# Reordering the work of two batch pairs: routers of batches 0 and 1 against the second half of the first FFN

### Which function is being tuned?

```python
# layer 0 attention: top-76 of each row of sim, from the context alone
sparse_mask = (sim >= top_k(sim, 76)[..., -1:])
A = sigmoid(sim) * sparse_mask;  A = (A + A.swapaxes(-1, -2)) * 0.5
x = x + tanh(g_xattn[0]) * ((1 - gamma) * layernorm(x) + gamma * A)
# layer 0 FFN: 4 experts, row n goes to expert n % 4
x = x + tanh(g_ffn[0]) * down(silu(gate(layernorm(x))) * up(layernorm(x)))
# layer 1 attention: the softmax itself is added
x = x + tanh(g_xattn[1]) * softmax(mask(scores(ctx) * layernorm(x)))
# layer 1 FFN: 64 experts of width 96, the 8 best of each row by softmax weight
x = x + tanh(g_ffn[1]) * moe(layernorm(x))
```

### Which lines change?

No size changes. The order of work on each engine does. The router of batches 0 and 1, which stood inside the second half of the first FFN, now comes before it on TensorE and ScalarE. On DVE, `add_layer0`, `masked_scores` and `add_softmax` of batches 0 and 1 come before `keep_top(3)`, and `choose_experts` and `place_rows` right behind it; `mix_adjacencies(3)`, and with it the second FFN half, comes after those. In that half DVE multiplies silu by up straight from PSUM, where ScalarE copied up to SBUF and GpSimd multiplied. GpSimd's inverse deviations are spread anew among its row writes. (`keep_top` also takes the rounds it runs as arguments, and all calls run all rounds.)

```diff
-            F_GATE[q], F_UP[q] = add_fill("gate", "act"), add_fill("up", "act")
+            F_GATE[q], F_UP[q] = add_fill("gate", "act"), add_fill("up", "act" if q < NE0 else "dve")
...
 # GpSimd
-            up_times_silu(0, range(NE0))
-            for n, b in ((1, 2), (1, 3), (2, 0), (2, 1)):
+            for q in range(NE0):
+                up_times_silu(q)
+            for n, b in ((1, 2), (2, 0), (2, 1), (3, 0), (3, 1)):
                 inverse_deviation(n, b)
-            up_times_silu(1, (0,))
-            inverse_deviation(3, 0)
-            up_times_silu(1, (1,))
-            inverse_deviation(3, 1)
-            up_times_silu(1, (2, 3))
...
-            place_rows(0, 0, 2)
+            place_rows(0, 0, 1)
+            inverse_deviation(1, 3)
+            place_rows(0, 1, PICKS)
+            place_rows(1, 0, 6)
             inverse_deviation(2, 2)
-            place_rows(0, 2, 4)
+            place_rows(1, 6, 8)
             inverse_deviation(2, 3)
-            place_rows(0, 4, 10)
+            place_rows(1, 8, 12)
             inverse_deviation(3, 2)
-            place_rows(0, 10, 13)
+            place_rows(1, 12, PICKS)
             inverse_deviation(3, 3)
-            place_rows(0, 13, PICKS)
-            place_rows(1, 0, PICKS)
             place_rows(2, 0, 8)
...
 # TensorE, behind expert_down0(NE0 - 1)
-            transpose_normed(F_XNT, xn, xn_ready, 2)
-            transpose_adj(3)
-            transpose_y0(0)
-            transpose_y0(1)
-            transpose_normed(F_XNT, xn, xn_ready, 3)
-            emptied(pe, F_XNT[3])
-            expert_gate_up0(NE0)
-            for q in range(NE0 + 1, 2 * NE0 - 1):
-                expert_gate_up0(q)
-                expert_down0(q - 1)
-            transpose_normed(F_XNT2, x_rows, x_rows_ready, 0)
-            transpose_normed(F_XNT2, x_rows, x_rows_ready, 1)
-            expert_gate_up0(2 * NE0 - 1)
-            pe.wait_ge(ld["router"], 16)
-            router_logits(0)
-            router_logits(1)
-            expert_down0(2 * NE0 - 2)
-            expert_down0(2 * NE0 - 1)
...
+            transpose_normed(F_XNT, xn, xn_ready, 2)
+            transpose_y0(0)
+            transpose_y0(1)
+            transpose_normed(F_XNT2, x_rows, x_rows_ready, 0)
+            transpose_normed(F_XNT2, x_rows, x_rows_ready, 1)
+            pe.wait_ge(ld["router"], 16)
+            router_logits(0)
+            router_logits(1)
             pe.wait_ge(consts_ready, 10)
             rank_rows(0)
             rank_rows(1)
+            transpose_adj(3)
+            transpose_normed(F_XNT, xn, xn_ready, 3)
+            emptied(pe, F_XNT[3])
+            expert_gate_up0(NE0)
+            for q in range(NE0 + 1, 2 * NE0):
+                expert_gate_up0(q)
+                expert_down0(q - 1)
+            expert_down0(2 * NE0 - 1)
             transpose_y0(2)
             transpose_y0(3)
-            transpose_normed(F_XNT2, x_rows, x_rows_ready, 2)
-            router_logits(2)
-            transpose_normed(F_XNT2, x_rows, x_rows_ready, 3)
-            rank_rows(2)
-            router_logits(3)
-            rank_rows(3)
+            for b in (2, 3):
+                transpose_normed(F_XNT2, x_rows, x_rows_ready, b)
+                router_logits(b)
+                rank_rows(b)
...
 # ScalarE
-                filled(F_UP[q])
-                act.copy(up0[:, q % 2], bank(F_UP[q])[:, 0:IC * TE]).then_inc(evac["act"], 1)
+                if q < NE0:
+                    filled(F_UP[q])
+                    act.copy(up0[:, q % 2], bank(F_UP[q])[:, 0:IC * TE]).then_inc(evac["act"], 1)
...
 # DVE
+            def up_times_silu(q):
+                filled(F_UP[q])
+                emptied(dve, F_GATE[q])
+                dve.wait_ge(bank_filled, F_DOWN[q - 2] + 1)
+                dve.tensor_tensor(h0_t[:, q % 2].rearrange("p i t -> p (i t)"), silu0[:, q % 2], bank(F_UP[q])[:, 0:IC * TE],
+                                  ALU.mult).then_inc(h0_ready, 1)
+                dve.wait_ge(h0_ready, q + 1)
+                dve.sem_inc(evac["dve"], 1)
...
-            keep_top(3)
-            mix_adjacencies(3)
-            statistics(1, 3)
+            dve.wait_ge(pen_ready, NT)
             for b in (0, 1):
                 add_layer0(b)
                 statistics(2, b)
-            dve.wait_ge(pen_ready, NT)
             emptied(dve, F_SCORE[B - 1])
             masked_scores(0)
             masked_scores(1)
             for b in (0, 1):
                 add_softmax(b)
                 statistics(3, b)
+            keep_top(3, 0, ROUNDS)
             choose_experts(0)
             choose_experts(1)
             place_rows(0)
             place_rows(1)
+            mix_adjacencies(3)
+            statistics(1, 3)
+            router_weights(0)
+            router_weights(1)
+            for q in range(NE0, 2 * NE0):
+                up_times_silu(q)
             for b in (2, 3):
                 add_layer0(b)
                 statistics(2, b)
...
-            choose_experts(2)
-            router_weights(0)
-            place_rows(2)
-            choose_experts(3)
-            router_weights(1)
-            place_rows(3)
+            for b in (2, 3):
+                choose_experts(b)
+                place_rows(b)
```

More of the change, by code:

```diff
@@ L281, in gated_layers_kernel @@
         F_XNT[2] = add_fill("xnt", "act")
+        F_YT[0], F_YT[1] = add_fill("yt", "dve"), add_fill("yt", "dve")
+        F_RANK = {}
+        F_XNT2[0], F_XNT2[1] = add_fill("xnt2", "act"), add_fill("xnt2", "act")
+        F_LOGIT[0], F_LOGIT[1] = add_fill("logit", "act"), add_fill("logit", "act")
+        F_RANK[0], F_RANK[1] = add_fill("rank", "dve"), add_fill("rank", "dve")
         F_ADJT[3] = add_fill("adjt", "dve")
-        F_YT[0], F_YT[1] = add_fill("yt", "dve"), add_fill("yt", "dve")
         F_XNT[3] = add_fill("xnt", "act")
         add_gate_up_fills(NE0)
-        for q in range(NE0 + 1, 2 * NE0 - 1):
+        for q in range(NE0 + 1, 2 * NE0):
             add_gate_up_fills(q)
             add_down_fill(q - 1)
[L289 to L292, removed]
         add_down_fill(2 * NE0 - 1)
-        F_RANK = {}
-        F_RANK[0], F_RANK[1] = add_fill("rank", "dve"), add_fill("rank", "dve")
         F_YT[2], F_YT[3] = add_fill("yt", "dve"), add_fill("yt", "dve")
         F_XNT2[2], F_LOGIT[2] = add_fill("xnt2", "act"), add_fill("logit", "act")
-        F_XNT2[3] = add_fill("xnt2", "act")
         F_RANK[2] = add_fill("rank", "dve")
-        F_LOGIT[3] = add_fill("logit", "act")
+        F_XNT2[3], F_LOGIT[3] = add_fill("xnt2", "act"), add_fill("logit", "act")
         F_RANK[3] = add_fill("rank", "dve")
@@ L312, in bank @@
             return psum[:, i % N_BANKS, :]
-        LAYERNORMS = ((0, None), (1, 0), (1, 1), (1, 2), (1, 3), (2, 0), (2, 1), (3, 0), (3, 1), (2, 2), (2, 3), (3, 2), (3, 3))
+        LAYERNORMS = ((0, None), (1, 0), (1, 1), (1, 2), (2, 0), (2, 1), (3, 0), (3, 1), (1, 3), (2, 2), (2, 3), (3, 2), (3, 3))
         def layernorm_count(n, b):
@@ L477, in inverse_deviation @@
                 pool.tensor_tensor(shift[:, n, tiles], neg_mean[:, n, tiles], rstd[:, n, tiles], ALU.mult).then_inc(shift_ready, 1)
[L479 to L486, removed]
+            def up_times_silu(q):
+                emptied(pool, F_UP[q])
+                if q >= 2:
+                    pool.wait_ge(bank_filled, F_DOWN[q - 2] + 1)
+                pool.tensor_tensor(h0_t[:, q % 2].rearrange("p i t -> p (i t)"), silu0[:, q % 2], up0[:, q % 2],
+                                   ALU.mult).then_inc(h0_ready, 1)
             inverse_deviation(0, None)
@@ L924, in _ @@
             act.preload_act_table(ACT.Exp)
-            for b in (2, 3):
-                normalise(1, b)
-                evacuate_xnt(F_XNT, True, b)
+            normalise(1, 2)
+            evacuate_xnt(F_XNT, True, 2)
             exp_scores(0)
             exp_scores(1)
[L930 to L933, removed]
             normalise(3, 0)
-            silu_and_up0(NE0 + 2)
-            evacuate_down(NE0 + 1)
             normalise(3, 1)
@@ L939, in _ @@
             evacuate_xnt(F_XNT2, False, 1)
-            silu_and_up0(2 * NE0 - 1)
             copy_logits(0)
             copy_logits(1)
-            evacuate_down(2 * NE0 - 2)
+            exp_logits(0)
+            exp_logits(1)
+            normalise(1, 3)
+            evacuate_xnt(F_XNT, True, 3)
+            act.preload_act_table(ACT.Silu)
+            silu_and_up0(NE0)
+            for q in range(NE0 + 1, 2 * NE0):
+                silu_and_up0(q)
+                evacuate_down(q - 1)
             evacuate_down(2 * NE0 - 1)
             act.preload_act_table(ACT.Exp)
-            exp_logits(0)
-            exp_logits(1)
+            finish_x3(0)
+            finish_x3(1)
             exp_scores(2)
             exp_scores(3)
-            finish_x3(0)
-            finish_x3(1)
             normalise(3, 2)
             evacuate_xnt(F_XNT2, False, 2)
-            finish_x3(2)
+            copy_logits(2)
```

(20 more changed lines are left out.)

### Where does the old version spend its time?

One profiled execution on the slowest core, in us unless ns is written; L12 is line 12 of the kernel. 1 busy time (PEld: TensorE's weight loads), 2 busy tenths in 40 slices (PEclk: granted clock), 3 DMA queues, 4 the chain that ended last, 5 costly groups with the idle time before them and its releaser, 6 DMA issues.

```text
span 406.9 us, 7438 instructions
## 1 busy us (share of the span) xinstructions
PE 288.7 (71%) x2042; PEld 234.1 (58%) x2042; DVE 232.1 (57%) x1114; ACT 138.5 (34%) x393; POOL 212.2 (52%) x257
## 2 busy tenths in 40 slices
PE   5898168227820601799876967989999988861997
PEld 1345058126820500688765756878888866641886
DVE  0799999989398382355622443565655543341352
ACT  2263354305534520144433323444444433330000
POOL 2722012003348777777777777777777775550000
PEclk9999999656985555699999899999999999995999
DMA  4899997253016733999999999849999999826981
GB/s 139 290 342 302 295 328 231 65 170 94 1 49 196 248 129 129 304 346 326 327 326 324 322 321 304 256 126 296 302 299 310 302 301 290 250 72 250 355 299 59
DMA packets 72983, 98.39 MB, mean 242 GB/s; under 512 B 13007, under 2 KB 66144, under 8 KB 71920
## 3 DMA queue, kind: packets, MB, share of 16 engines
q1 hardware_dynamic: 63728, 79.03, 63.3%
q0 software_dynamic: 9216, 18.90, 14.6%
HBM read 62.23 MB, written 39.85 MB: 251 GB/s over the span
## 4 chain that ended last, share of the span: by engine, by line
PE 43%; DVE 21%; DMA 15%; POOL 11%; issue 5%; ACT 3%; SPq 1%; DVEq 0%; POOLq 0%; ACTq 0%
PE psum L756 15%; PE psum L765 10%; POOL expert_rows L514 8%; PE psum L812 7%; DVE work L1036 5%; DVE top L1032 5%; PE psum L745 4%; DMA token_picks<-adj,target 3%; DMA token_picks<-down_w,target 3%; DMA gu_w<-expert_rows 3%; DMA sim<-expert_rows 3%; DVE stats L1007 2%; PE psum L576 2%; PE psum L570 2%; DVE xn L1154 2%
## 5 line engine op out<-in xcount | busy, mean ns | idle before, releaser
L765 PE MATMUL psum<-proj_t,gu_w 96*96 96x256 f32 x254 | 77.3, 386 | 5.6 <-DVE gu_w L1247 5.6
L514 POOL DMA_INDIRECT expert_rows<-x_rows,place_at x64 | 62.4, 975 | 23.8 <-issue 22.6
L534 POOL DMA_INDIRECT token_picks<-down_w,target x64 | 58.7, 917 | 23.6 <-issue 12.9
L534 POOL DMA_INDIRECT token_picks<-adj,target x63 | 57.8, 918 | 22.6 <-issue 15.3
L967 ACT ACTIVATE gu_w<-psum 96x96 f32<-96x96 f32 x127 | 31.3, 246 | 106.1 <-PE psum L756 104.2
L1247 DVE TENSOR_TENSOR gu_w<-gu_w,psum 96x96 f32<-96x96 f32 x127 | 31.7, 249 | 57.6 <-ACT gu_w L967 56.8
L756 PE MATMUL psum<-gu_w,wgu 128*96 128x96 f32 x504 | 56.1, 256 | 7.1 <-DVE gu_w L1242 7.1
L756 PEld LDWEIGHTS psum<-gu_w,wgu 128*96 128x96 f32 x504 | 50.1, 171 | 8.6 <-DVE gu_w L1242 8.5
L1242 DVE COPY gu_w<-psum 128x192 f32<-128x192 f32 x127 | 43.7, 344 | 0.0
L745 PEld LDWEIGHTS psum<-ident,gu_w 96*128 96x128 f32 x160 | 22.1, 145 | 27.9 <-issue 12.2
L745 PE MATMUL psum<-ident,gu_w 96*128 96x96 f32 x160 | 27.8, 257 | 13.1 <-DMA gu_w<-expert_rows 12.8
(11 more groups left out here) (182 smaller groups left out, 447.4 us busy)
## 6 DMA issues: line engine op xcount, KB each, us to landing
expert_rows<-empty_rows SPq DMA_DIRECT2D x1, 15360.0 KB, 72.2
wgu<-in_L_ffn_w_gate_up SPq DMA_DIRECT2D x57, 192.0 KB
proj_t<-in_L_ffn_w_down SPq DMA_DIRECT2D x113, 96.0 KB
gu_w<-expert_rows SPq DMA_DIRECT2D x80, 120.0 KB
base<-in_L_ffn_w_gate_up SPq DMA_DIRECT2D x35, 192.0 KB
sim<-expert_rows SPq DMA_DIRECT2D x48, 120.0 KB, 2.0
pen<-in_L_ffn_w_gate_up SPq DMA_DIRECT2D x21, 192.0 KB
gu_w<-in_L_ffn_gate_up_proj SPq DMA_DIRECT2D x4, 512.0 KB, 8.1
```

Source lines behind the costliest of these rows:

```text
L514: pool.indirect_dma_start(rows_dram, bass.IndirectOffsetOnAxis(ap=place_at[:, t, k:k + 1], axis=0), x_rows[:, t, :], None).then_inc(placed ...
L534: pool.indirect_dma_start(picks_dram, bass.IndirectOffsetOnAxis(ap=target[0:SLOTS, n, i:i + 1], axis=0), y_slots[n][0:SLOTS, i, :], None, ...
L765: last = pe.matmul(psum[0:SLOTS, 4 + e % 2, i * D:(i + 1) * D], h1_t[:, e % 2, i * SLOTS:(i + 1) * SLOTS], wd[:, n, :], start=True, stop=True)
```

### How long did it take before?

| | before |
|---|---|
| median of 3 runs | 409.88 us |
| profiled execution, its own time | 408.69 us |
| span in the profile | 406.9 us |
| PE (matmul) busy | 288.7 us, 71% |
| DVE busy | 232.1 us, 57% |
| POOL busy | 212.2 us, 52% |
| ACT busy | 138.5 us, 34% |
| L514, POOL, rows written to regions | x64, mean 975 ns |
| L534, POOL, results written by token | x64 and x63, mean 917 and 918 ns |
| L1032, DVE, MAX8 of the top-k | x72, mean 413 ns |
| L1036, DVE, MATCH_REPLACE8 | x64, mean 408 ns |
| stretch 120 to 162 us | PE 9.01, DVE 26.37, POOL 32.89 us busy |
| stretch 162 to 200 us | PE 33.99, POOL 28.68 us busy, DMA share 1.02, 319 GB/s |
| stretch 200 to 252 us | PE 39.14, POOL 39.23 us busy, DMA share 1.05, 321 GB/s |

### Did it help?

Change in run time: +3.1%.

| | before | after |
|---|---|---|
| median | 409.39 us (10 runs, 404.96 to 413.16) | 421.21 us (10 runs, 419.41 to 422.68) |
| ratio to before | | 1.0307, 95% interval 1.0271 to 1.0344 |
| profiled execution, its own time | 408.69 us | 422.48 us |
| span in the profile | 406.9 us | 420.7 us |
| PE, DVE, ACT, POOL busy | 288.7, 232.1, 138.5, 212.2 us | 293.5, 234.1, 138.2, 209.2 us |

The kernel is 3.1% slower, about 12.6 us by the ratio. Busy times hardly moved: between -3 and +5 us on any engine. What moved is idle time. In the kernel after, the helper lines have other numbers: GpSimd's row write is L505 (L514 before), its result write L526 (L534), the slot transposes are L732 (L745), the first matmuls of a unit L743 (L756), the overflow matmul L723 (L736).

A forecast was written before the change was run, and what follows sets the result against it. The start of the second FFN, waiting for GpSimd's row writes of batches 0 and 1, was taken as the bound. First unit 14 us later, perhaps 3 us given back by DMA: net +11, 421 us, 80% range 411 to 429.

The forecast's parts named there:

- The gain for batches 0 and 1 would be small: Router of batches 0 and 1: experts chosen at about 107 instead of 110.66 us, under 4 us gained, GpSimd losing 2.4.
- The other condition becomes the later one: Second FFN's start: overflow matmul at 177.5 instead of 152.54 us, first unit near 179 instead of 164.81, 14 us later.
- The length of the FFN half: Second half of the first FFN: about 15.5 us long, from about 120 us to y transposes at 135.5.
- Inverse deviations behind the row writes: GpSimd's list: some 3 us added before the overflow matmul, inverse deviations standing behind 21 row writes at 1.26 us each.
- The slack: Before the second FFN: rows were the later condition, so batches 2 and 3 had some 10 us to spare.
- Full rings give back 3 us: Units of the second FFN: DMA share above 1 up to 252 us, so rings already full return perhaps 3 us.
- the forecast's way to no slowdown: Units and FFN half: full rings return 6 us or more, FFN half several us shorter; about 412 us; within 2%: 0.29.
- The sum: Whole kernel: first unit 14 us later, perhaps 3 us given back by full rings, net +11, 421 us.

### Why was the prediction right, and where its terms were off?

**The main cause.** The second FFN could start only when two things were done: the rows of batches 0 and 1 in DRAM, and the count and overflow list (the list of regions that hold more rows than one unit takes) of all four batches. Before, TensorE had its overflow matmul at 152.54 us and then idled 10.65 us for the rows. The change put the whole second half of the first FFN behind the routers of batches 0 and 1, so batches 2 and 3 came later: the overflow matmul moved to 175.21 us, 22.7 us later, the idle for rows vanished, and the first gate matmul of the second FFN moved from 165.87 to 180.45 us. The kernel went from 409.39 to 421.21 us. With only the overflow list made 27.9 us late in the old kernel it took 428.78 us, 20.1 us over before, as its first gate matmul came 19.8 us late; with it made 10.0 us late the kernel took 409.33 us, unchanged. With the changed kernel's work for batches 2 and 3 put in a shorter order (inverse deviations earlier on GpSimd, batch 3 normalised ahead of batch 2's logits, two router weights out of the way; nothing left out) it took 409.86 us, ratio 1.0003.

**The gain for batches 0 and 1 would be small: right.** The forecast was experts chosen at about 107 us instead of 110.66; it was 106.94. DVE started on the first FFN's sum at 77.92 us instead of 89.61, but batch 3's top-k of some 14.7 us still stood before the choice. GpSimd then waited 2.60 us for batch 3's first layernorm (forecast 2.4), and the last row write of batch 1 was issued at 158.54 instead of 159.99 us. The forecast had read 158.73 us for the old kernel; that was the last write but one, an error of 1.3 us that its sum doesn't use.

**The other condition becomes the later one: right.** The forecast had the FFN half begin at about 120 us (measured 120.09), the overflow matmul at 177.5 us (175.21), the slot transposes near 179 (177.66). The Trainium skill, in "Trainium Architecture — The Big Picture", section "Inside one NeuronCore", says that each engine has its own instruction stream and that engines meet only through semaphores. The trace agrees: the same slot transposes were released by a row load in one kernel and by DVE's last list step in the other, 12.85 us later.

**The length of the FFN half: off by 2.3 us.** It was put at 15.5 us and took 13.15 (120.09 to 133.24). The old 19.92 us held the transposes and logits of batches 0 and 1 and idle time for GpSimd's products; taking them out shortened it more than assumed.

**Inverse deviations behind the row writes: right in kind, and in size by luck.** A term of some 3 us was added for them, on top of the FFN half and the old way from the y transposes to the overflow matmul. That way grew from 38.78 to 41.97 us, 3.2 us, so the term looks right. But with the four inverse deviations alone moved ahead it was 35.2 us (133.65 to 168.86): their late places cost 6.8 us of it, and the rest of the new order had made it 3.6 us shorter. That kernel took 415.43 us, 6.2 us less. Nor do the terms add up as the forecast had it. In the changed kernel DVE had written batch 2's variance at 135.87 us, and GpSimd came to the inverse deviation only at 143.50, behind its 22nd row write (the forecast counted 21), 1.26 us apart. The later of the two was GpSimd. From these times, as an estimate, an FFN half up to some 7 us longer would have changed nothing, so its error of 2.3 us didn't count either.

**The slack: some 10 us assumed, 8.1 found.** The forecast's sum stopped at the slot transposes. On DVE two router weights follow the overflow list and stand ahead of the first slot copies. In the old kernel DVE idled ahead of the first of these copies:

```profile
165.40 0.15 DVE L1241 COPY target<-gu_w 96x1 uint32<-96x1 uint32 x1 [7.95 <-PE psum L745]
```

It would have been ready for it at 157.32 us (the overflow matmul's 152.54 plus the 4.78 that separate the two in the changed kernel, 175.21 to 179.99), and copied at 165.40: 8.08 us of slack. The kernels with a late list agree: 9.97 us late moved the first gate matmul by 2.12, 27.89 by 19.79. This adds 1.7 us that the forecast had left out.

**Full rings give back 3 us, as DMA limits the units: the step that failed.** The forecast took a refund from DMA, whose share is above 1 up to 252 us: a late start would find its loads done. In the changed kernel the loads were indeed done early, and DMA moved next to nothing from 177 to 184 us (the last three columns are granted clock, DMA share and GB/s):

```profile
177.00:184.00 7.00, 4.45 (x24) 4.02 (x25) 3.91 (x25) 0.49 (x2) 0.00 (x0) 0.50 0.00 1
```

Yet the units went no faster. From GpSimd's first result write to its last row write it took 69.75 us in the old kernel (172.61 to 242.36), 69.79 in the changed one (185.74 to 255.53) and 69.71 with only the list 27.9 us late (190.95 to 260.66). In this stretch GpSimd issued its writes one behind the other, 1.2 to 1.3 us apart, with some 0.3 us of idle between them. So the units went at the pace of GpSimd's writes and not of the loads; no run took writes away from GpSimd, so this is read from the traces. The first gate matmul was 14.6 us late, GpSimd's first result write 13.1 us (172.61 to 185.74), the kernel 12.6 (11.1 to 14.1). With the list alone late they were 19.8, 18.3 and 20.1 (16.5 to 23.7). The 1.5 us between the first two marks are slack on GpSimd, not a refund of DMA: before, it was busy with row writes until 172.3 us and could not have taken the first result sooner. What is left for DMA is 13.1 less 12.6, 0.5 us (-1.0 to 2.0). This also answers the forecast's way to no slowdown, full rings that give back 6 us or more.

**The sum.** +11 us was forecast, +12.6 measured by the ratio. The start was put 1.3 us too late at the slot transposes (179 against 177.66), 1.7 us of router weights were left out behind them, and 3 us of refund were taken where 2.0 were seen from the first gate matmul on. Errors of both signs met, and the two medians differ by only 11.8 us, so that 421 us met 421.21 so closely is luck.

**The product on DVE.** The forecast gave it no term. With silu times up in the second FFN half moved to DVE alone, in the old kernel, it took 411.61 us, 1.0058 of before, because of where it stood, among DVE's work on batches 0 and 1. In the changed kernel the products wait for TensorE (1.37 to 5.63 us idle before each) and belong to the FFN half, which had some 7 us to spare; undoing them there was not tried, but all of the loss was removed with them in place.

### What carries over to other kernels?

A stage that starts on two conditions has slack on one of them. Bringing the late condition forward gains only what its own queue allows, while the cost is taken from the slack of the other. Work out both arrival times before and after; here the served condition gained 1.5 us and the other lost 22.7 with 8.1 to spare. Look also for short producer steps, such as a tiny inverse deviation, placed at fixed points among long series of DMA issues: where the work around them shifts in time, those points have to be placed anew. And before a high DMA share is taken for the limit of a stage, look whether one engine issues without a gap through it: here GpSimd did, and 7 us of loads done ahead gave nothing back.

### What did the runs show of the hardware?

- A layernorm about 1 us late went with a lower clock and cost more than itself. With silu times up moved to DVE alone, batch 1's last layernorm came about 1 us later, TensorE's busy time in 104 to 108 us fell from 2.77 to 1.78 us and the granted clock in the next 4 us from 1.00 to 0.57. So 16 matmuls took 3.48 us instead of 1.95, and GpSimd's first row write came 2.2 us later. The granted clock moves between the two levels of 1.2 and 2.4 GHz. The Trainium skill, "TensorE: Matmul & The Clock Gate", section "Part 1: The HAM clock gate", has the idle array at 1.2 GHz and the busy one at 2.4 GHz; the trace agrees: in the old kernel the granted clock was 0.50 over 120 to 162 us, where TensorE was busy 9.01 of 42 us, and 1.00 over 177 to 184 us, where it was busy throughout. In both the old and the changed kernel the first units' matmuls start at the low clock (8 matmuls in 1.59 us, later 0.84).
- GpSimd's indirect row writes began 1.26 us apart in the kernels before and after (142.53 behind 141.26 us after, 158.73 behind 157.46 before), at a DMA share of about 0.5 over 120 to 162 us. Among the units its row and result writes began 1.2 to 1.3 us apart, at a share of 1.05. So the 64 row writes are, as an estimate from this spacing, themselves some 80 us of GpSimd's time, and the DMA share hardly changed it.
- A DVE operation on 128x128 in a chain, each waiting for the one before, took 0.31 us from one start to the next (27.93 us for 90), 0.05 us above what similar operations in the overflow list showed (170.18 to 170.44 us in the kernel after).
